# Attention tiles of four batches: one tile of lower and one of upper queries, lower ones against 32 keys

**Trace summary.** How to read it: one execution, slowest core, us unless ns; L and a number is a source line. 1 busy time by engine, 2 the same in 40 slices (tenths; PEclk the granted TensorE clock), 3 DMA queues, 4 the chain that set the end, 5 groups by cost and what they waited for, 6 DMA issues and landing times.

```text
span 528.0 us, 11205 instructions
## 1 busy us (share of the span) xinstructions
PE 507.8 (96%) x3332; PEld 403.9 (76%) x3332; DVE 417.3 (79%) x987; ACT 337.3 (64%) x630; POOL 349.7 (66%) x349
## 2 busy tenths in 40 slices
PE   7989999999999999999999999989899999999995
PEld 4757778878877887887788777777688787788884
DVE  5699789789879888887888788965888776775764
ACT  3657667566666666675666667764667666766553
POOL 3646657576576656665764764816888778778884
PEclk9999999999999999999999999999999999999999
DMA  8041011010110110110100002004225144253251
GB/s 269 19 163 34 7 42 31 11 40 1 39 40 0 40 40 0 40 40 0 40 10 29 30 27 101 1 2 161 82 83 161 61 143 128 75 160 101 84 181 40
DMA packets 21005, 33.74 MB, mean 64 GB/s; under 512 B 3891, under 2 KB 8051, under 8 KB 20851
## 3 DMA queue, kind: packets, MB, share of 16 engines
q1 hardware_dynamic: 20080, 31.84, 19.5%
q10 hardware_dynamic: 898, 1.58, 0.9%
HBM read 31.04 MB, written 2.36 MB: 63 GB/s over the span
## 4 chain that ended last, share of the span: by engine, by line
PE 63%; POOL 12%; issue 9%; DVE 8%; ACT 5%; DMA 1%; ACTq 1%; POOLq 0%; DVEq 0%; SPq 0%
PE bank L486 12%; PE bank L488 12%; PE bank L487 12%; PE bank L531 11%; POOL keys L448 9%; PE bank L551 9%; PE bank L540 6%; DVE r_lo L991 3%; POOL r_lo L453 2%; DVE keys L1271 1%; ACT r_hi L797 1%; ACT probs L797 1%; DMA keys<-in_wq 1%; PE bank L575 1%; ACT probs L863 1%
## 5 line engine op out<-in xcount | busy, mean ns | idle before, releaser
L991 DVE TENSOR_TENSOR r_lo<-bank,r_hi 128x512 fp32r<-128x512 f32 (+1 forms) x135 | 84.4, 684 | 39.6 <-ACT r_hi L797 37.2
L385 POOL TENSOR_TENSOR probs<-probs,inv 128x512 f32<-128x512 f32 x63 | 64.9, 1050 | 73.1 <-DVE inv L1081 73.1
L448 POOL TENSOR_TENSOR keys<-keys 128x512 f32<-128x512 f32 x64 | 88.3, 1386 | 29.4 <-DVE keys L1271 27.2
L797 ACT ACTIVATE r_hi<-bank 128x512 fp32r<-128x512 f32 (+1 forms) x135 | 70.0, 603 | 52.3 <-PE bank L551 52.3
L377 POOL TENSOR_TENSOR probs<-probs,row_max 128x512 f32<-128x512 f32 x60 | 62.6, 1044 | 39.1 <-DVE row_max L1069 39.1
L486 PE MATMUL bank<-ct_hi,m_hi 128*128 128x256 f32 x256 | 76.0, 297 | 2.3 <-DVE m_lo L991 1.7
L797 ACT ACTIVATE keys<-bank 128x512 f32<-128x512 f32 x128 | 72.7, 590 | 8.3 <-PE bank L488 6.6
L486 PE MATMUL bank<-r_hi,b_hi 128*128 128x256 f32 x256 | 72.9, 285 | 0.1
L487 PE MATMUL bank<-r_hi,b_lo 128*128 128x256 f32 x256 | 72.4, 283 | 0.0
L488 PE MATMUL bank<-r_lo,b_hi 128*128 128x256 f32 x256 | 72.3, 283 | 0.0
L488 PE MATMUL bank<-ct_lo,m_hi 128*128 128x256 f32 x256 | 72.2, 282 | 0.0
(11 more groups left out here) (148 smaller groups left out, 1230.5 us busy)
## 6 DMA issues: line engine op xcount, KB each, us to landing
keys<-routes SPq DMA_DIRECT2D x128, 128.0 KB, 2.9
craw<-in_ctx SPq DMA_DIRECT2D x32, 128.0 KB, 2.8
ctr<-in_ctx_t SPq DMA_DIRECT2D x16, 128.0 KB, 2.2
xt<-in_x_t SPq DMA_DIRECT2D x16, 128.0 KB, 2.3
out_x<-craw SPq DMA_DIRECT2D x8, 256.0 KB, 2.9
xall<-in_x SPq DMA_DIRECT2D x1, 1536.0 KB, 7.2
keys<-in_w_gate SPq DMA_DIRECT2D x1, 576.0 KB, 3.5
keys<-in_wq SPq DMA_DIRECT2D x2, 256.0 KB, 4.0
```

The costliest lines, as they stand in the source:

```text
L385: nc.gpsimd.tensor_tensor(part, part, inv[:, 8 * half:8 * half + 8].unsqueeze(2).to_broadcast([P, 8, SEQ]), ALU.mult).then_inc(probs_made, 1)
L448: nc.gpsimd.tensor_tensor(at, at, ring[:, n, :], ALU.mult).then_inc(scaled, 1)
L797: copy = lambda dst, src: nc.scalar.activation(dst, src, ACT.Copy)
L991: sub = lambda dst, a, b: nc.vector.tensor_tensor(dst, a, b, ALU.subtract)
```

**Old kernel.**

| what | value |
|---|---|
| measured time, median of 3 | 529.44 us |
| the profiled execution's own time | 529.75 us |
| span of its trace | 528.0 us |
| TensorE busy | 507.8 us (96%) |
| VectorE busy | 417.3 us (79%) |
| ScalarE busy | 337.3 us (64%) |
| GpSimd busy | 349.7 us (66%) |
| granted clock, all 40 slices of the span | 9 (tenths, 90% or more) |

**Reference program.**

```python
q = (query @ Wq.T).reshape(batch, seq, N_HEADS, HEAD_DIM)
k = (key @ Wk.T).reshape(batch, seq, N_HEADS, HEAD_DIM)
v = (value @ Wv.T).reshape(batch, seq, N_HEADS, HEAD_DIM)
weights = jnp.einsum('bqhd,bkhd->bhqk', q, k) * scale
weights = weights + reweight[:, None, None, :]
if future_mask:
    causal = jnp.triu(jnp.full((seq, seq), neg_inf, dtype=weights.dtype), k=1)
    weights = weights + causal
weights = jax.nn.softmax(weights, axis=-1)
out = jnp.einsum('bhqk,bkhd->bqhd', weights, v).reshape(batch, seq, -1)
return out @ Wo.T + bo
```

**Patch.** A tile of 128 rows holds the same half of the queries of four batches, instead of all queries of two. A group has one tile of lower queries (0 to 31 of each batch, against 32 keys, one bank of scores) and one of upper queries (32 to 63, against 64 keys, two banks). Each score matmul makes 32 output partitions. The products of probabilities and context go by batch, 32 lower and 32 upper queries together, after both tiles have been transposed; three batches have theirs in the upper slot and the fourth in the next lower slot. Key blocks go through two banks, one of which is also a bank of scores, and `r_hi` and `r_lo` hold one group instead of two. The order of work on all engines is rewritten for the two slots, and the rows of x are permuted on the host, outside the measured time. The diff, cut:

```diff
-        key_bank = [bank[2], bank[3], bank[4], bank[2]]
-        pv_bank = [bank[0:2], bank[3:5]]
+        key_bank = [bank[2], bank[6]] * 4
+        pv_bank = [bank[0:2], bank[3:5], bank[0:2], bank[3:5]]
...
-        r_hi = sb("r_hi", [P, 2, HEADS, GT], F32R)
-        r_lo = sb("r_lo", [P, 2, HEADS, GT], F32R)
-        pt_hi = sb("pt_hi", [P, 8, P], F32R)
-        pt_lo = sb("pt_lo", [P, 8, P], F32R)
+        r_hi = sb("r_hi", [P, HEADS, GT], F32R)
+        r_lo = sb("r_lo", [P, HEADS, GT], F32R)
+        x2_hi = sb("x2_hi", [P, 2, 4 * P], F32R)
+        x2_lo = sb("x2_lo", [P, 2, 4 * P], F32R)
+        hid_hi = sb("hid_hi", [P, 6, 4 * P], F32R)
+        hid_lo = sb("hid_lo", [P, 6, 4 * P], F32R)
...
+        of_batch = lambda t, a, b: t.rearrange("p (n a) (r b q) -> p a b n r q", a=2, r=2, q=HALF)[:, a, b]
...
+        def nth(group, r, half=0):
+
+
+            return 3 * group + (2 + half if r else 1)
+
+        def probs_part(r, half):
+
+            if r == 0:
+                return probs[:, 0, :, 0:HALF], slice(0, HEADS)
+            return probs[:, 1, 8 * half:8 * half + 8, :], slice(8 * half, 8 * half + 8)
...
-            def scores(pair, s, mask_too=False):
-
-                parity, r = s // 2, s % 2
-                for half in range(2):
-                    at_least(pe, masked, 2 * (pair - 1) + half + 1)
+            def scores(group, parity, r, mask_too=False):
+
+                for half in range(1 + r):
+                    if r == 0:
+                        at_least(pe, masked, 3 * group - 1)
+                    else:
+                        at_least(pe, masked, 3 * group + 1 - half)
                     if mask_too:
                         nc.tensor.matmul(score_bank[half][:], ident_b[:],
-                                         maskb[:, bass.ds(pair, 1), :].to_broadcast([P, 8, SEQ]),
+                                         mask_up[:, bass.ds(group, 1), :].to_broadcast([P, 8, SEQ]),
                                          start=True, stop=False)
-                    for b in range(2):
-                        col = r * P + b * SEQ
-                        last = nc.tensor.matmul(score_bank[half][b * SEQ:(b + 1) * SEQ, :],
-                                                xt[:, parity, col:col + SEQ],
-                                                keys[:, parity, 8 * half:8 * half + 8, col:col + SEQ],
+                    for b in range(4):
+                        queries, first_key = r * P + b * HALF, b * SEQ
+                        part = (keys[:, parity, :, first_key:first_key + HALF] if r == 0 else
+                                keys[:, parity, 8 * half:8 * half + 8, first_key:first_key + SEQ])
+                        last = nc.tensor.matmul(score_bank[half][b * HALF:(b + 1) * HALF, :],
+                                                xt[:, parity, queries:queries + HALF], part,
                                                 start=not mask_too, stop=True)
                     last.then_inc(scores_done, 1)
...
-            def probs_by_ctx(s, b):
-
-                parity, r = s // 2, s % 2
+            def probs_by_ctx(parity, b):
+
                 for part in range(3):
                     w = c_lo if part == 1 else c_hi
                     m = pt_lo if part == 2 else pt_hi
                     for h2 in range(2):
                         rows = slice(h2 * SEQ, (h2 + 1) * SEQ)
-                        last = nc.tensor.matmul(pv_bank[b][h2][:], w[rows, parity, 2 * r + b, :],
-                                                m[rows, :, b * SEQ:(b + 1) * SEQ],
+                        last = nc.tensor.matmul(pv_bank[b][h2][:], w[rows, parity, b, :],
+                                                m[rows, :, :, b * HALF:(b + 1) * HALF],
                                                 start=(part == 0), stop=(part == 2))
                         if part == 2:
                             last.then_inc(pv_done, 1)
...
+            def lower_slot(i, parity, first, last):
+
+
+                group = 2 * i + parity
+                start_up, last_group = first and parity == 0, last and parity == 1
+                if start_up:
+                    pe.wait_ge(mask_made, 2)
+                elif not last_group:
+                    pe.wait_ge(keys_copied, 8 * group + 12)
+                scores(group, parity, 1, last_group)
+                if not start_up:
+                    pe.wait_ge(r_lo_made, 8 * group - 4)
+                    probs_by_ctx(1 - parity, 3)
+
+                if not last_group:
+                    pe.wait_ge(b_lo_made, 1) if start_up else pe.wait_ge(keys_copied, 8 * group + 11)
+                    project_keys(1 - parity, 4, key_bank[4])
+                if start_up:
+                    pe.wait_ge(zero_made, 3)
+                    pe.wait_ge(mask_made, 3)
+                else:
+                    pe.wait_ge(r_lo_made, 8 * group - 3)
+                pe.wait_ge(probs_made, nth(group, 0))
+                turn_probs(0, 0)
+                if not start_up:
+                    pe.wait_ge(r_lo_made, 8 * group - 2)
+                turn_probs(0, 1)
+                if not last_group:
+                    pe.wait_ge(masked, nth(group, 1, 1))
+                    project_keys(1 - parity, 5, key_bank[5])
+                if last_group:
+                    logits(0, key_bank[0])
+                if not start_up:
+                    pe.wait_ge(r_lo_made, 8 * group)
+                    at_least(pe, attn_copied, group - 1)
+                    at_least(pe, x2_made, group - 1)
+                    add_heads(range(HEADS // 2))
+                if not last_group:
+                    pe.wait_ge(keys_copied, 8 * group + 13)
+                    project_keys(1 - parity, 6, key_bank[6])
+                    pe.wait_ge(keys_copied, 8 * group + 14)
+                    project_keys(1 - parity, 7, key_bank[7])
+
+            def upper_slot(i, parity, first, last):
+
+
+                group = 2 * i + parity
+                last_group = last and parity == 1
+                more_keys = not last
+                if not (first and parity == 0):
+                    add_heads(range(HEADS // 2, HEADS))
+                if not last_group:
+                    pe.wait_ge(xt_landed[1 - parity], 16 * (i + parity + 1))
+                    pe.wait_ge(keys_copied, 8 * group + 16)
+                    scores(group + 1, 1 - parity, 0)
+
+                pe.wait_ge(pt_lo_made, 4 * group + 1)
+                pe.wait_ge(probs_made, nth(group, 1, 0))
+                turn_probs(1, 0)
+                pe.wait_ge(pt_lo_made, 4 * group + 2)
+                if last_group:
+                    pe.wait_ge(probs_late, 1)
+                else:
+                    pe.wait_ge(probs_made, nth(group, 1, 1))
+                turn_probs(1, 1)
+
+                if more_keys:
+                    pe.wait_ge(ct_lo_made, group + 3)
+                    project_keys(parity, 0, key_bank[0])
+                    project_keys(parity, 1, key_bank[1])
+                if last_group:
+                    pe.wait_ge(masked, 3 * GROUPS)
+                    turn_x2(1, x2_bank, xn2)
+                if last and not last_group:
+                    turn_x2(0, key_bank[0], xn2_first)
+
+                pe.wait_ge(pt_lo_made, 4 * group + 4)
+                pe.wait_ge(ctx_lo_made, group + 1)
+                probs_by_ctx(parity, 0)
+                if more_keys:
+                    pe.wait_ge(keys_copied, 8 * group + 17)
+                    project_keys(parity, 2, key_bank[2])
+                if first and parity == 0:
+                    pe.wait_ge(b_lo_made, 3)
+                probs_by_ctx(parity, 1)
+                if more_keys:
+                    pe.wait_ge(keys_copied, 8 * group + 18)
+                    project_keys(parity, 3, key_bank[3])
+                if not (first and parity == 0):
+                    turn_attn(group - 1, acc[:, GT:2 * GT])
+                pe.wait_ge(r_lo_made, 8 * group + 2)
+                probs_by_ctx(parity, 2)
...
+            def lower_slot(i, parity, first, last):
+                group = 2 * i + parity
+                start_up, last_group = first and parity == 0, last and parity == 1
+                if not start_up:
+                    r_high(group - 1, 3)
+                probs_t_high(group, 0, 0)
+                probs_t_high(group, 0, 1)
+                for half in range(2):
+                    exponentials(group, 1, i, 2 * parity + 1, half, last_group)
+                    if last_group:
+                        weight_high(2 + half)
+                if last_group:
+                    act.wait_ge(pt_done, 4 * group + 2)
+                    layer_norm2(1, xn2)
+                else:
+                    for j in range(4, 8):
+                        keys_out(group + 1, 1 - parity, j, key_bank[j])
...
+                if more_keys:
+                    keys_out(group + 2, parity, 0, key_bank[0])
+                    keys_out(group + 2, parity, 1, key_bank[1])
```

(180 more changed lines are left out.)

383 lines of the change are left out of this document (96 added, 287 removed).

**After the run.** New time over old: 1.0543, so slower.

The changed kernel takes 558.39 us (median of 4 runs, 555.92 to 560.8), against 529.51 us before (median of 4, the three runs already named and one more): 1.0543 times as long, with an interval of 1.0495 to 1.0591. The profiled execution took 555.92 us, its span is 554.2 us.

A forecast was written before the change was run, and what follows sets the result against it. TensorE alone was taken to bound the attention loop: 19.5 + 0.6 + 1.4 = 21.5 us per group, 1.1 us more, 15 us over some 14 steady groups, giving 543 us, range 522 to 560.

The forecast's parts named there:

- The forecast of these waits: TensorE in the attention loop: 0.6 us before the upper slot's first context product, 1.4 us before the lower slot's head sum.
- The gain on scores: Score matmuls: three banks per group instead of four, 0.93 us a bank if four 32-column matmuls run side by side.
- The worse case of only two running at a time: Score matmuls: 32-column matmuls run only two at a time, TensorE's work grows 1.9 us per group, about 560 us.
- the other matmuls keep their number: Matmuls other than scores stay as many, so TensorE's own work falls from 20.4 to 19.5 us per group.
- start, end and experts: The parts outside the steady attention groups were said to stay within 2 us.
- The starting value: Attention loop before the change: a slot of 10.22 us, so 20.4 us of TensorE work per group.

**Why the direction was right and the size too small.**

**The main cause.** The new order of work puts what TensorE needs too close behind what makes it, in a loop where TensorE was never idle. Two waits per group of four batches arose, 1.6 us together: TensorE waits for the low parts of the fourth batch before the head sum (0.8 and 1.0 us in turn, 0.9 on average) and for the low parts of the transposed probabilities before the first context product (0.7 us). With the maxima of the changed kernel taken over a single key, nothing else altered, VectorE came earlier and the kernel took 538.2 us instead of 558.4: 20.2 of the 28.9 us lost came back, and the group went from 22.1 to 20.9 us. The 13 steady groups make 15.7 us of the difference between the profiled runs. With that done in the upper tiles alone it took 541.9 us, and just the wait before the head sum closed.

**The forecast of these waits** (0.6 us before the first product, 1.4 us before the head sum, in a sum that made 15 us over the loop after the gain on scores) was right in kind and place. The first measured 0.7, the second 0.9 us on average. The second was too high since VectorE reached the masks of the upper tile about 1.9 us into the slot, not 2.4: the ScalarE copies of the third batch were ready when its products were done.

**The gain on scores** was as forecast: three banks instead of four, and four 32-column matmuls side by side take 0.93 to 1.00 us a bank where two 64-column ones took 0.93. That gave back 0.9 us per group. The worse case of only two running at a time did not occur.

**The step that failed** is "the other matmuls keep their number, so TensorE's own work falls from 20.4 to 19.5 us per group". They kept their number, not their time. The context products use matmuls on 64 rows, all others around them 128; each passage costs. Before, a group had two such blocks, now four. Setting the products of the unchanged kernel apart, with the same work and no waits, made its slots 0.4 us longer each (26 slots, 539.9 us against 529.5 to 530.5); setting the head sums apart in the same way, all on 128 rows, cost nothing (530.0 us, ratio 1.0001). By that measure two more such blocks are 0.8 us per group. The blocks of the changed kernel show the same: its context products take 0.5 us more per group, its key blocks without their waits 0.2 us more and the transposes of the output 0.2 us more. That eats most of the gain on scores. The Trainium skill, TensorEngine Tiling (Array Packing), Key Properties, says that changing the tiling mode, "not just tile", drains TensorE; by that rule the trace agrees, with 0.4 us for going in and out once. The forecast also started from 20.4 us for a group that took 20.65, one slot doubled instead of two kinds of slot added.

**A second step failed: start, end and experts** were said to stay within 2 us, and in the profiled run they grew by 7.5 us. The experts stayed (0.2 us), and so nearly did the start (1.0 us). The last two groups took 6.3 us more than before: 3.0 us are what two steady groups lose, about 1.4 us a stretch at half clock, and the rest, about 2 us, goes by the trace to waits that are longer than in the loop. In the last group but one, TensorE waits 1.27 and 0.93 us before context products, in the last 1.10 us before its head sums and 1.14 and 0.99 us before context products. These two groups have no key blocks in the upper slot any more that could stand between the transposes and the products. Shortening the maxima left nearly all of these waits as they were. They are also most of why the kernel with the short maxima still stands at 538.2 us: its last two groups take 42.0 us against 36.7 before the change, and its steady groups 0.24 us more than before. No run took the waits of the end away, so their part was not tested by itself.

**The sum.** Forecast were 21.5 us for a group: 1.1 us more than before, 15 us over 14 groups, and 543 us in all. Measured were 22.1 us. The starting value was 0.2 us too low, the changes between half and all rows, put at nothing, are 0.8 us, and the waits were put 0.4 us too high. The last two errors work against each other, so it is in part luck that the forecast for the group came as near as it did. As growth over the kernel before, a steady group has 1.5 us: -0.9 for scores, +1.6 for the waits, +0.8 for these changes and the smaller pieces around them. The 13 groups between start and end make 18.7 us. The end adds 6.3, start and experts 1.2, and 2.5 us are the difference between the profiled run (555.9 us) and the median.

**What of it is the clock.** The four runs of the changed kernel took 555.9, 557.8, 560.8 and 559.0 us at mean granted clocks of 0.994, 0.987, 0.984 and 0.982. The same kernel with two products together took 551.35 us at 1.0 and 555.28 us at 0.988. In the profiled run of the changed kernel the lower clock came in the first and the last group, both times behind waits of TensorE. A wait does not bring it each time: with the maxima short in the upper tiles alone, the last group had the same wait of 1.10 us and stayed at full clock, and its head sums took 5.86 us instead of 7.35. So what else decides stays open. The clock's part in the loss is a few microseconds; the steady groups, which make 18.7 us of it, ran at full clock in both kernels.

**What to carry to other kernels.**

Where one engine is never idle, a change that saves it work is worth only what survives the new order: count for each wait of that engine the work left between producer and consumer, and compare it with the chain of the other engines, whose lower busy share is no protection. Count blocks as well as matmuls: in this kernel each excursion of TensorE from 128-row to 64-row matmuls and back cost about 0.4 us, so such matmuls belong together, as far as the order makes no new wait: with two products put together in the kernel with the short maxima, the blocks shrank by 0.4 us a group, and a wait of 0.4 us for a copy took it back. Look at the end of a loop by itself, where the work that covered a wait may be missing. An operation made short without altering its place (a maximum over one key) is a cheap test of whether a wait is the loss.

**What the runs showed of the hardware that was not expected.**

The passage from all rows to half rows and back costs 0.4 us. The weight loads show it. In the kernel before with its products set apart:

```profile
159.25 0.19 PEld L551 LDWEIGHTS bank<-pt_lo,c_hi 64*128 64x128 f32 x2
159.80 0.19 PEld L486 LDWEIGHTS bank<-r_hi,b_hi 128*128 128x128 f32 x1 [0.36 <-issue]
159.91 0.19 PEld L487 LDWEIGHTS bank<-r_hi,b_lo 128*128 128x128 f32 x1
```

Inside a block the next load starts with the matmul before it: the load of the last product at 159.25 us, with the matmul that starts at 159.25 us, ahead of its own at 159.48 us. The first load for all rows starts only at 159.80 us, together with its own matmul, and nothing that the profile shows held it.

The granted clock fell to half in short stretches of the changed kernel; the profiled run of the kernel before shows none. The first group of the changed kernel, timeline of TensorE:

```profile
28.02 1.06 PE L561 MATMUL bank<-ident,probs 128*128 128x128 f32 x8 [0.50 <-issue]
29.89 0.38 PE L504 MATMUL bank<-ct_hi,m_hi 128*128 128x256 f32 x1 [0.80 <-DVE probs L1117]
...
30.47 0.28 PE L505 MATMUL bank<-ct_hi,m_lo 128*128 128x256 f32 x1
30.58 0.28 PE L506 MATMUL bank<-ct_lo,m_hi 128*128 128x256 f32 x1
32.97 0.54 PE L504 MATMUL bank<-ct_hi,m_hi 128*128 128x256 f32 x1 [2.11 <-ACT keys L829]
33.31 0.42 PE L505 MATMUL bank<-ct_hi,m_lo 128*128 128x256 f32 x1
33.52 0.42 PE L506 MATMUL bank<-ct_lo,m_hi 128*128 128x256 f32 x1
```

After 2.11 us of idle time, and waits of 0.50 and 0.80 us shortly before, matmuls of 256 columns follow each other every 0.21 us instead of 0.12. The stretches of this kernel and then of the one with two products together. The columns are the stretch, its length, busy time (and instructions) of TensorE, its weight loads, VectorE, ScalarE and GpSimd, granted clock, DMA share and GB/s:

```profile
31.00:37.00 6.00, 3.30 (x16) 2.79 (x20) 4.08 (x11) 3.06 (x6) 3.53 (x5) 0.72 0.15 35
359.00:365.00 6.00, 5.10 (x30) 5.10 (x31) 5.48 (x11) 3.95 (x9) 4.64 (x5) 0.72 0.01 3
```

```profile
31.00:43.00 12.00, 9.26 (x42) 7.19 (x44) 6.88 (x15) 4.95 (x10) 5.11 (x6) 0.57 0.09 20
```

A mean of 0.72 or 0.57 is a mixture of the two levels, 2.4 and 1.2 GHz. In the second stretch the head sums of the last group, 48 matmuls, took 7.35 us instead of 5.94. In the third the lower level lasted longer, and the next group began 2.5 us later (47.6 us from the start against 45.1 us in the changed kernel). The Trainium skill, TensorE: Matmul & The Clock Gate, What's actually happening, says that the gate goes by how busy TensorE has been recently. The rows agree in so far as both stretches of the changed kernel follow waits; a wait of 1.10 us at the same place in another run was not followed by one.
